# Rounded attention scores from unmasked queries and four masked copies of the keys, with the masked low parts of the queries made on GpSimd

## The chip, the cores and the metric

The kernel runs on 1 core of one Trainium2 chip. The metric is the device time of one execution in microseconds (us). The median of three runs of the kernel before is 1785.79 us. Engines are named as in the profile: PE is TensorE (PEld its weight loads), DVE is VectorE, ACT is ScalarE, POOL is GpSimd, SP issues the transfers.

## The reference

Input `x` is 32 sequences of 128 tokens by 128 features, `ctx_1024` a context of the same shape. Two layers are computed, each an attention part and an expert part with residuals:

```
x = x + xattn0(layernorm(x), ctx)     # causal self attention, cross attention, feed forward, three layernorms
x = x + moe0(layernorm(x))            # 4 layers, 4 experts, two chosen, 128 -> 512 -> 128
x = x + xattn1(ctx, ctx, layernorm(x))# cross attention
x = x + moe1(layernorm(x))            # 8 experts of 64, two chosen, and a shared one

def mha(q_in, kv_in):                 # 16 heads of 8 features
    q, k, v = q_in @ Wq + bq, kv_in @ Wk + bk, kv_in @ Wv + bv
    scores = q @ k.T / sqrt(8)        # per head, 128 x 128; causal: -1e9 above the diagonal
    return softmax(scores) @ v
```

There are three attentions, each over 32 sequences: the causal one, the cross attention of the first layer with its feed forward part, and the cross attention of the second layer.

## The kernel before

The three attentions are one function, `attention`, called with `ph` 0, 1 and 2. Each goes over 8 groups of 4 sequences (`GB = 4`, 512 tokens); `over_groups` unrolls the first and last groups and loops over the others. A group has 8 units (`UNITS`), two for each sequence, each with 8 of the 16 heads. A unit takes 64 of the 128 rows of the features, as two strips of 32 rows (`head_rows(u, r)`, r = 0 and 1) with four heads of 8 features in each strip. Units with odd numbers take the other two strips.

The scores of a unit are made twice. The exact ones stand transposed in `ST` (keys on the partitions, queries along the row; two units are held) as a sum of three products of rounded numbers, `kL QH + kH QH + kH QL`: `kH` and `kL` are the rounded keys and what rounding took away, `QH` and `QL` the same for the queries. `QH` and `QL` each hold four copies, in which copy j keeps only the features of head j of each strip (`K.head[:, j:j+1]` is the mask column), so that one matmul of 512 columns gives four heads. The rounded scores stand in `SA` (queries on the partitions, room for one unit), only from `QH` and `kH`, in eight matmuls of 128 columns (L365). VectorE takes the maximum over keys from `SA` (`maximum`, L710), TensorE adds the negative maximum to `ST` (`less_maximum`, L407), ScalarE takes the exponential into `PT` (`exps`, L626), and TensorE multiplies by the values in the next unit (`weigh`, L423).

The order on each engine is written out by hand in `body`, and engines wait for each other by counted semaphores. For unit u TensorE issues: the kL scores of u, then the rounded scores of u + 1 (`begin_rounded` waits for the maximum of u, since `SA` has room for one unit), the QH and QL scores of u, `weigh` of u - 1, `less_maximum` of u; between them the transposes and projections of the next group by unit (x transposed in u = 0, q projected in 1, k in 2, v in 5; in the second attention also the feed forward part of the group two before, `ff_turn`, `ff_up` and `ff_down` in units 4 to 7). `ff_up` of unit 6 (L461) reuses a bank that VectorE must have emptied into V (`values`, L702). In the first attention, `masked` (L346) adds causal masks to `SA` and `ST` by small matmuls.

ScalarE makes the next group's operands between the exponentials: `q_bias` in u = 1 (`qT` and its rounded copy `qF`), `k_bias` in u = 2 (`kT`, `kH`), `QH` by `q_heads` (L595) in units 1, 3, 4, 5, one copy each, `QL` by `q_lows` (L603) in units 3, 4, 5, 6. GpSimd makes `qD = qT - qF` (`q_difference`, L893) and `kL = kT - kH` (`k_difference`, L886) once a group, behind `spread(g, 2)`, and behind these come `source`, `spread(g, 3)` (it lays V out for `weigh`), the outputs and `spread(g + 1, 0)`. In the second attention `source` (L862) makes XS on GpSimd.

VectorE in unit u starts with the maximum of u + 1. In unit 3 of the first and third attention it then normalises the input of the group after next (`apply_input`, four instructions of L188, from X to XS) and reads the output projection (`read_output`, L736 or L741). In unit 5 of the second attention it does `ff_apply` (four of L188, from F to Fn), `output_stats` and `values`.

Before the first group of an attention the same steps stand in a row on ScalarE: `q_bias`, four `q_heads`, `k_bias`, four `q_lows`.

Of the kernel before, what the change touches and what calls it, by code (L numbers as in the profile page):

```python
# [25 lines left out]
P = 128  # L26
GB = 4
GT = GB * P
# [171 lines left out]
def attention_tiles(sb):  # L200

    return Names(
        XS=sb("XS", [P, 2, GB, P], F32),
        XT=sb("XT", [P, 2, GT], F32),
        CS=sb("CS", [P, 2, GB, P], F32),
        CT=sb("CT", [P, 2, GT], F32),
        qT=sb("qT", [P, GT], F32), qF=sb("qF", [P, GT], F32R), qD=sb("qD", [P, GT], F32),
        QH=sb("QH", [P, 2, 4, GT], F32R),
        QL=sb("QL", [P, 2, 4, GT], F32R),
        kT=sb("kT", [P, GT], F32),  # L210
        kH=sb("kH", [P, 2, GT], F32R),
        kL=sb("kL", [P, 2, GT], F32R),
        V=sb("V", [P, GB, P], F32),
        VE=sb("VE", [P, 2, NH, QR], F32),
        negm=sb("negm", [P, 2, HU], BF16),
        PT=sb("PT", [P, 2, HU, P], F32),
        OS=sb("OS", [P, 2, 2, P], F32),
        rden=sb("rden", [P, 2, NH], F32),
        On=sb("On", [P, 2, GB, P], F32),
        OT=sb("OT", [P, GT], F32),  # L220
        Z=sb("Z", [P, GB, P], F32), Zn=sb("Zn", [P, GB, P], F32),
        tin=short_norm_tiles(sb, "ti"), tout=short_norm_tiles(sb, "to"))


def attention(nc, block, ps, s, A, ph, NG, X, Y, W, bq, bk, bv, bo, gain, shift, next_bo, ctx_dram, K, causal, ff=None):
# [19 lines left out]
    ZEROED = 1 if ph < 2 else 2  # L245
    HE = HD + 1
    with ExitStack() as ctx:
# [5 lines left out]
        qF, qD = A.qF, A.qD  # L253
        rden, On, OT, Z, Zn, tin, tout = A.rden, A.On, A.OT, A.Z, A.Zn, A.tin, A.tout
        LEAD = 4 if ff else 2
        HEADS_AT = {1: 0, 3: 1, 4: 2, 5: 3}
        LOWS_AT = {3: 0, 4: 1, 5: 2, 6: 3}
# [40 lines left out]
        def _(pe):  # L298
# [50 lines left out]
            def begin_rounded(g, u):  # L349

                if u == 0:
                    pe.wait_ge(s.qh_ready, 4 * (G0 + g + 1))
                    pe.wait_ge(s.k_read, G0 + g + 1)
                if some(U0 + UNITS * g + u):
                    pe.wait_ge(s.max_done, U0 + UNITS * g + u)
                if causal:
                    for c in range(4):
                        masked(u, c, K.maskq, lambda r: SA[:, r, :], c == 0)

            def rounded_scores(par, u, j):  # L360

                t = tokens(u)
                for r in range(2):
                    rows = head_rows(u, r)
                    ins = pe.matmul(SA[:, r, j * P:(j + 1) * P], QH[rows, par, j, t], kH[rows, par, t],  # L365
                                    start=not causal, stop=not causal or j == 3)
                if j == 3:
                    ins.then_inc(s.sa_done, 1)

            def begin_scores(g, u):  # L370

                U = U0 + UNITS * g + u
                if u == 0:
                    pe.wait_ge(s.ql_ready, G0 + g + 1)
                    pe.wait_ge(s.kl_ready, G0 + g + 1)
# [11 lines left out]
            def both_scores(g, par, u, following):  # L387
# [3 lines left out]
                if following:  # L391
                    g1, par1, u1 = following
                    begin_rounded(g1, u1)
                    for j in range(4):
                        rounded_scores(par1, u1, j)
# [84 lines left out]
            for j in range(4):  # L480
                rounded_scores(0, 0, j)
# [79 lines left out]
        def _(act):  # L561
# [12 lines left out]
            def q_bias(g, par):  # L574
                act.wait_ge(s.q_done, G0 + g + 1)
                if some(G0 + g):
                    act.wait_ge(s.qd_ready, G0 + g)
                act.activation(qT[:, :], MA, ACT.Identity, bias=bq)
                act.activation(qF[:, :], MA, ACT.Identity, bias=bq).then_inc(s.q_ready, 1)
# [9 lines left out]

            def q_heads(g, par, heads):  # L590
# [6 lines left out]

            def q_lows(g, par, heads):
                act.wait_ge(s.qd_ready, G0 + g + 1)
                if some(U0 + UNITS * (g - 1)):  # L600
                    act.wait_ge(s.st_done, U0 + UNITS * (g - 1))
                for j in heads:
                    ins = act.activation(QL[:, par, j, :], qD[:, :], ACT.Copy, scale=K.head[:, j:j + 1])  # L603
                    if j == 3:
                        ins.then_inc(s.ql_ready, 1)
# [250 lines left out]
        def _(pool):  # L856
# [32 lines left out]
            def q_difference(g):  # L889
                pool.wait_ge(s.q_ready, G0 + g + 1)  # L890
                if some(G0 + g):
                    pool.wait_ge(s.ql_ready, G0 + g)
                pool.tensor_tensor(qD[:, :], qT[:, :], qF[:, :].bitcast(F32), ALU.subtract).then_inc(s.qd_ready, 1)  # L893
# [47 lines left out]
            q_difference(0)  # L941
            k_difference(0, 0)
            spread(0, 0, 0)
# [7 lines left out]
            def body(g, par, first, last):  # L951
# [766 lines left out]
ATT_SEMS = ("zeroed qd_ready shifted ql_ready qh_ready kl_ready k_read c_transposed ct_ready x_transposed xt_ready "  # L1718
# [200 lines left out]
```

## Time and profile before

| | |
|---|---|
| three runs | 1785.9, 1781.16, 1785.79 us; median 1785.79 |
| profiled execution | 1782.78 us, its span 1781.0 us |
| PE busy | 1634.9 us (92% of the span) |
| DVE busy | 974.7 us (55%) |
| ACT busy | 897.2 us (50%) |
| POOL busy | 677.3 us (38%) |
| mean granted TensorE clock | 0.957 of full speed |
| first attention | from about 34 to 236 us of the span |
| second attention | from about 257 to 471 us |
| third attention | from about 1432 to 1619 us |

The profile is of one execution. A row of a view in order of time has the start in us from the beginning of the span, the time in us, the engine, the line of the kernel, the operation, `out<-in` and the number of instructions merged into the row; in brackets stands the idle time of the engine ahead of it and what ended it. Matmuls are pipelined: the recorded time of one includes its way through the array, so that successive ones overlap. Tiles of the first two attentions end in `_a`, of the third in `_b`.

### The profile page before, as it was taken

What the parts mean: (1) busy time and instruction counts of PE and PEld (TensorE: products, weight loads), DVE (VectorE), ACT (ScalarE), POOL (GpSimd) and SP (SyncE); (2) the same over time, 40 slices, a digit from 0 to 9 for tenths busy, and PEclk for the clock granted to TensorE, in tenths of its full rate; (3) what the DMA queues carried; (4) which work ended last, traced back from release to release, by engine and by line L of the source; (5) the groups of instructions that cost most, each with busy time, mean ns of one, the idle gap of its engine ahead of it and who ended that gap; (6) DMA issues with size and microseconds to landing.
All of it is one profiled execution on the core that took longest, in us unless ns stands there. A gap on an engine that the chain in (4) does not pass through costs nothing. (4 is left out here: it accounts for less than half of the span.)

```text
span 1781.0 us, 42746 instructions
## 1 busy us (share of the span) xinstructions
PE 1634.9 (92%) x16282; PEld 1345.7 (76%) x16282; DVE 974.7 (55%) x3352; ACT 897.2 (50%) x1370; POOL 677.3 (38%) x847
## 2 busy tenths in 40 slices
PE   4999979999759999999999999999999899995878
PEld 2776756666538988899999999999999756664666
DVE  2675635666756656445344354454454256666675
ACT  3776747767314343443444434444444377772543
POOL 2343333445344643445433544434535323221000
PEclk9998979999869999999999999999999889997899
DMA  4000000000020000010000100000000000000000
GB/s 160 3 3 3 3 13 14 8 8 2 1 83 1 2 1 0 1 54 1 1 0 1 54 1 1 1 1 1 1 1 0 19 13 14 7 1 1 12 13 24
DMA packets 18711, 23.57 MB, mean 13 GB/s; under 512 B 1648, under 2 KB 15472, under 8 KB 17520
## 3 DMA queue, kind: packets, MB, share of 16 engines
q1 hardware_dynamic: 18544, 21.28, 3.6%
q8 instruction: 113, 1.85, 0.4%
q14 instruction: 54, 0.44, 0.1%
HBM read 19.18 MB, written 2.10 MB: 12 GB/s over the span
## 5 line engine op out<-in xcount | busy, mean ns | idle before, releaser
L1225 ACT ACTIVATE moe_HT<-ps,moe_B 128x512 f32<-128x512 f32 x512 | 340.7, 692 | 369.2 <-PE ps L1142 368.6
L1155 PEld LDWEIGHTS ps<-moe_W,moe_HT 128*128 128x128 f32 x4096 | 476.5, 192 | 16.8 <-DVE moe_ACC L1320 7.4
L1155 PE MATMUL ps<-moe_W,moe_HT 128*128 128x128 f32 x4096 | 478.1, 275 | 5.3 <-DVE moe_ACC L1320 5.3
L1320 DVE SCALAR_TENSOR_TENSOR moe_ACC<-ps,moe_G,moe_ACC 128x128 f32<-128x128 f32 x384 | 108.0, 344 | 330.3 <-POOL moe_ACC L1401 201.2
L1140 PE MATMUL ps<-moe_XH,moe_WH 128*128 128x512 f32 x512 | 215.1, 420 | 0.0
L1391 POOL TENSOR_TENSOR moe_ACC<-Y,moe_SG 128x512 f32<-128x512 f32 x32 | 33.3, 1041 | 459.2 <-DVE moe_SG L1308 446.9
L1141 PE MATMUL ps<-moe_XH,moe_WL 128*128 128x512 f32 x512 | 203.4, 397 | 0.0
L1142 PE MATMUL ps<-moe_XL,moe_WH 128*128 128x512 f32 x512 | 202.6, 396 | 0.0
L710 DVE TENSOR_REDUCE negm_a<-ps 128x8 bf16<-128x1024 f32 x128 | 156.3, 1221 | 57.8 <-PE ps L365 54.5
L1401 POOL TENSOR_TENSOR moe_ACC<-moe_ACC,moe_TB 128x512 f32<-128x512 f32 x128 | 163.6, 1278 | 15.2 <-POOL moe_TB L1397 10.1
L626 ACT ACTIVATE PT_a<-ps 128x1024 f32<-128x1024 f32 x128 | 130.9, 1023 | 71.9 <-PE ps L407 68.7
L1397 POOL TENSOR_TENSOR moe_TB<-moe_B,moe_G 128x512 f32<-128x512 f32 x128 | 134.5, 1051 | 0.0
L1142 PEld LDWEIGHTS ps<-moe_XL,moe_WH 128*128 128x128 f32 x512 | 98.1, 192 | 22.7
L1140 PEld LDWEIGHTS ps<-moe_XH,moe_WH 128*128 128x128 f32 x512 | 98.4, 192 | 16.9
L1141 PEld LDWEIGHTS ps<-moe_XH,moe_WL 128*128 128x128 f32 x512 | 98.5, 192 | 16.5
L710 DVE TENSOR_REDUCE negm_b<-ps 128x8 bf16<-128x1024 f32 x64 | 78.2, 1222 | 31.1 <-PE ps L365 29.7
L365 PE MATMUL ps<-kH_a,QH_a 32*128 32x128 f32 x1024 | 86.1, 287 | 1.6 <-DVE negm_a L710 1.6
L423 PE MATMUL ps<-PT_a,VE_a 128*32 128x128 f32 x2048 | 83.6, 280 | 4.0 <-ACT PT_a L626 2.1
L876 POOL TENSOR_TENSOR VE_a<-V_a,const 128x64 f32<-128x64 f32 x128 | 38.5, 323 | 128.1 <-PE ps L423 124.8
L1206 ACT ACTIVATE moe_XF<-ps 128x512 f32<-128x512 f32 x32 | 19.2, 599 | 132.1 <-PE ps L1117 132.1
L407 PEld LDWEIGHTS ps<-cb,negm_a 128*128 128x128 bf16 x1024 | 62.0, 99 | 25.2 <-issue 21.9
L626 ACT ACTIVATE PT_b<-ps 128x1024 f32<-128x1024 f32 x64 | 65.5, 1024 | 30.3 <-PE ps L407 28.0
(287 smaller groups left out, 3036.4 us busy)
## 6 DMA issues: line engine op xcount, KB each, us to landing
moe_W<-mw_d SPq DMA_DIRECT2D x6, 1024.0 KB, 5.8
w_first<-mw_d SPq DMA_DIRECT2D x2, 1024.0 KB, 6.1
CS_a<-ctx_d SPq DMA_DIRECT2D x8, 256.0 KB, 2.8
CS_b<-ctx_d SPq DMA_DIRECT2D x8, 256.0 KB, 2.7
out_d<-last_O SPq DMA_DIRECT2D x8, 256.0 KB, 2.2
moe_B<-mb_d SPq DMA_DIRECT2D x4, 256.0 KB, 7.1
rows<-rows_d SPq DMA_DIRECT2D x1, 896.0 KB, 6.7
const<-const_d SPq DMA_DIRECT2D x1, 670.0 KB, 4.0
```

The source lines that it names most:

```text
L365: ins = pe.matmul(SA[:, r, j * P:(j + 1) * P], QH[rows, par, j, t], kH[rows, par, t], start=not causal, stop=not causal or j == 3)
L423: ins = pe.matmul(OB[QR * j:QR * (j + 1), half * P:(half + 1) * P], VE[:, b % 2, HU * half + h, :], PT[:, u % 2, h, :], start=i == 0, stop ...
L626: act.activation(PT[:, u % 2, :, :].rearrange("p h q -> p (h q)"), ST[:, 2 * (u % 2):2 * (u % 2) + 2, :].rearrange("p a n -> p (a n)"), AC ...
L710: dve.tensor_reduce(negm[:, u % 2, :], SA.rearrange("p r (j k) -> p (r j) k", j=4), AX_X, ALU.max, negate=True).then_inc(s.max_done, 1)
L1140: pe.matmul(HB[:, c, :], WH[:, l % 2, e, f], XH[:, par, :], start=True, stop=False)
L1141: pe.matmul(HB[:, c, :], WL[:, l % 2, e, f], XH[:, par, :], start=False, stop=False)
L1142: pe.matmul(HB[:, c, :], WH[:, l % 2, e, f], XL[:, par, :], start=False, stop=True)\
L1155: ins = pe.matmul(YB[:, e % 2, b * P:(b + 1) * P], HT[:, e % 2, c, b * P:(b + 1) * P], W2[:, l % 2, e, c, :], start=c == 0, stop=c == FC - 1)
L1225: act.activation(HT[:, e % 2, c, :], HB[:, c, :], ACT.Gelu, bias=B1[:, j:j + 1])\
L1320: ins = dve.scalar_tensor_tensor(out=seq(Y, g, b) if e == E - 1 else ACC[:, par, b:b + 1, :], in0=YB[:, e % 2, b * P:(b + 1) * P].unsqueez ...
L1397: pool.tensor_tensor(TB[:, e % 2, :, :], B2[:, l % 2, e, :].unsqueeze(1).to_broadcast([P, GB, P]), G[:, par, :, e:e + 1].to_broadcast([P, ...
L1401: pool.tensor_tensor(ACC[:, par, :, :], ACC[:, par, :, :], TB[:, e % 2, :, :], ALU.add)\
```

## The change

The rounded scores take the unmasked rounded queries `qF` as weights and four masked copies of the keys, `KM`, as the moving operand: two matmuls of 512 columns for a unit where eight of 128 stood. `KM` is made on ScalarE by `key_heads` in the units in which `q_lows` and part of `q_heads` stood; `q_heads` moves to units 1, 4, 5, 6. `QL` is made on GpSimd, by four multiplications `qD` times the broadcast mask column, behind `k_difference`. `qF` gets two buffers. The waits of TensorE follow: `begin_rounded` waits for `qF` and `KM`, `begin_scores` for `kH`, `QH`, `QL` and `kL`.

```diff
-        qT=sb("qT", [P, GT], F32), qF=sb("qF", [P, GT], F32R), qD=sb("qD", [P, GT], F32),
+        qT=sb("qT", [P, GT], F32), qF=sb("qF", [P, 2, GT], F32R), qD=sb("qD", [P, GT], F32),
+        KM=sb("KM", [P, 2, 4, GT], F32R),
...
-        HEADS_AT = {1: 0, 3: 1, 4: 2, 5: 3}
-        LOWS_AT = {3: 0, 4: 1, 5: 2, 6: 3}
+        KEYS_AT = {3: (0, 1), 4: (2,), 5: (3,)}
+        HEADS_AT = {1: (0,), 4: (1,), 5: (2,), 6: (3,)}
...
                 if u == 0:
-                    pe.wait_ge(s.qh_ready, 4 * (G0 + g + 1))
-                    pe.wait_ge(s.k_read, G0 + g + 1)
+                    pe.wait_ge(s.q_ready, G0 + g + 1)
+                    pe.wait_ge(s.km_ready, 4 * (G0 + g + 1))
...
-            def rounded_scores(par, u, j):
+            def rounded_scores(par, u):
                 t = tokens(u)
                 for r in range(2):
                     rows = head_rows(u, r)
-                    ins = pe.matmul(SA[:, r, j * P:(j + 1) * P], QH[rows, par, j, t], kH[rows, par, t],
-                                    start=not causal, stop=not causal or j == 3)
-                if j == 3:
-                    ins.then_inc(s.sa_done, 1)
+                    ins = pe.matmul(SA[:, r, :], qF[rows, par, t], KM[rows, par, :, t], start=not causal, stop=True)
+                ins.then_inc(s.sa_done, 1)
...
                 if u == 0:
-                    pe.wait_ge(s.ql_ready, G0 + g + 1)
+                    pe.wait_ge(s.k_read, G0 + g + 1)
+                    pe.wait_ge(s.qh_ready, 4 * (G0 + g + 1))
+                    pe.wait_ge(s.ql_ready, QL_SIGNALS * (G0 + g + 1))
                     pe.wait_ge(s.kl_ready, G0 + g + 1)
...
+            def key_heads(g, par, heads):
+                act.wait_ge(s.k_read, G0 + g + 1)
+                if some(U0 + UNITS * (g - 1)):
+                    act.wait_ge(s.max_done, U0 + UNITS * (g - 1))
+                for j in heads:
+                    act.activation(KM[:, par, j, :], kT[:, :], ACT.Copy, scale=K.head[:, j:j + 1])\
+                       .then_inc(s.km_ready, 1)
...
             q_bias(0, 0)
+            k_bias(0, 0)
+            key_heads(0, 0, range(4))
             q_heads(0, 0, range(4))
-            k_bias(0, 0)
-            q_lows(0, 0, range(4))
...
+                    if u in KEYS_AT and not last:
+                        key_heads(g + 1, 1 - par, KEYS_AT[u])
                     if u in HEADS_AT and not last:
-                        q_heads(g + 1, 1 - par, (HEADS_AT[u],))
-                    if u in LOWS_AT and not last:
-                        q_lows(g + 1, 1 - par, (LOWS_AT[u],))
+                        q_heads(g + 1, 1 - par, HEADS_AT[u])
...
+            def q_lows(g, par):
+                pool.wait_ge(s.qd_ready, G0 + g + 1)
+                if some(U0 + UNITS * (g - 1)):
+                    pool.wait_ge(s.st_done, U0 + UNITS * (g - 1))
+                for j in range(4):
+                    pool.tensor_tensor(QL[:, par, j, :], qD[:, :], K.head[:, j:j + 1].to_broadcast([P, GT]),
+                                       ALU.mult).then_inc(s.ql_ready, 1)
...
-            q_difference(0)
+            q_difference(0, 0)
             k_difference(0, 0)
+            q_lows(0, 0)
             spread(0, 0, 0)
...
-                    q_difference(g + 1)
+                    q_difference(g + 1, 1 - par)
                     k_difference(g + 1, 1 - par)
+                    q_lows(g + 1, 1 - par)
```

## Rows read from the trace of the kernel before

**Rows 1.** Engines' busy us (and instructions) in the three attentions, by windows, summed
```profile
sum 602.50, PE 583.55 PEld 403.50 DVE 386.09 ACT 419.28 POOL 221.24; mean PE 194.52 PEld 134.50 DVE 128.70 ACT 139.76 POOL 73.75
```

**Rows 2.** TensorE in order of time, a unit of the third attention
```profile
1478.25 0.50 PE L385 MATMUL ps<-QH_b,kL_b 32*128 32x512 f32 x2
...
1478.65 0.27 PE L365 MATMUL ps<-kH_b,QH_b 32*128 32x128 f32 x2
...
1479.14 0.65 PE L423 MATMUL ps<-PT_b,VE_b 128*32 128x128 f32 x16
```

**Rows 3.** The same view, the last unit of the third attention
```profile
1616.69 0.50 PE L385 MATMUL ps<-QH_b,kL_b 32*128 32x512 f32 x2
...
1617.58 0.53 PE L423 MATMUL ps<-PT_b,VE_b 128*32 128x128 f32 x12
```

**Rows 4.** The same view, a unit of the first attention, with masks
```profile
103.54 0.51 PE L385 MATMUL ps<-QH_a,kL_a 32*128 32x512 f32 x2
...
104.70 0.32 PE L423 MATMUL ps<-PT_a,VE_a 128*32 128x128 f32 x4
```

**Rows 5.** The same view, the last unit of the first attention
```profile
233.85 0.49 PE L385 MATMUL ps<-QH_a,kL_a 32*128 32x512 f32 x2
...
234.98 0.32 PE L423 MATMUL ps<-PT_a,VE_a 128*32 128x128 f32 x4
```

**Rows 6.** GpSimd's costliest groups by line, all of the span
```profile
L1391 POOL TENSOR_TENSOR moe_ACC<-Y,moe_SG 128x512 f32<-128x512 f32 x32 | 33.3, 1041 | 459.2 <-DVE moe_SG L1308 446.9
```

**Rows 7.** In order of time, the beginning of the third attention
```profile
1428.71 1.28 POOL L886 TENSOR_TENSOR kL_b<-kT_b,kH_b 128x512 fp32r<-128x512 f32 x1 [2.47 <-ACT kH_b L588]
...
1433.14 0.47 PE L365 MATMUL ps<-kH_b,QH_b 32*128 32x128 f32 x2 [0.79 <-DVE negm_b L710]
```

**Rows 8.** In order of time, GpSimd and VectorE in unit 3, third attention
```profile
1492.66 1.27 POOL L886 TENSOR_TENSOR kL_b<-kT_b,kH_b 128x512 fp32r<-128x512 f32 x1 [2.14 <-ACT kH_b L588]
...
1492.97 1.05 DVE L188 TENSOR_SCALAR XS_b<-X,ti_mv_b,ti_rs_b 128x128 f32 x1
```

**Rows 9.** VectorE alone, the same unit and the next
```profile
1492.97 1.82 DVE L188 TENSOR_SCALAR XS_b<-X,ti_mv_b,ti_rs_b 128x128 f32 x4
...
1495.30 1.21 DVE L710 TENSOR_REDUCE negm_b<-ps 128x8 bf16<-128x1024 f32 x1
```

**Rows 10.** TensorE, where unit 5 of that group begins
```profile
1496.48 0.50 PE L385 MATMUL ps<-QH_b,kL_b 32*128 32x512 f32 x2
```

**Rows 11.** VectorE and GpSimd at the end of the second attention
```profile
492.71 1.42 DVE L188 TENSOR_SCALAR Fn<-F,tf_mv,tf_rs 128x128 f32<-128x128 f32 x1
...
492.79 1.26 POOL L916 TENSOR_TENSOR YS<-Zn_a,rows 128x512 f32<-128x512 f32 x1
```

**Rows 12.** VectorE among the experts
```profile
542.60 1.13 DVE L112 SCALAR_TENSOR_TENSOR moe_t_y<-moe_t_b,moe_t_y 128x4 f32<-128x4 f32 x1
...
543.77 0.97 DVE L107 SCALAR_TENSOR_TENSOR moe_t_a<-moe_t_y 128x4 f32<-128x4 f32 x1
```

**Rows 13.** GpSimd in the same stretch
```profile
542.43 1.29 POOL L1401 TENSOR_TENSOR moe_ACC<-moe_ACC,moe_TB 128x512 f32<-128x512 f32 x1
...
543.68 1.04 POOL L1397 TENSOR_TENSOR moe_TB<-moe_B,moe_G 128x512 f32<-128x512 f32 x1
```

**Rows 14.** VectorE's maximum of unit 5, first attention
```profile
123.12 1.21 DVE L710 TENSOR_REDUCE negm_a<-ps 128x8 bf16<-128x1024 f32 x1
```

**Rows 15.** TensorE, where unit 5 of that group begins
```profile
124.85 0.50 PE L385 MATMUL ps<-QH_a,kL_a 32*128 32x512 f32 x2
```

**Rows 16.** GpSimd in unit 3, second attention
```profile
378.19 1.27 POOL L886 TENSOR_TENSOR kL_a<-kT_a,kH_a 128x512 fp32r<-128x512 f32 x1
```

**Rows 17.** VectorE in unit 5 of that group
```profile
381.53 1.11 DVE L188 TENSOR_SCALAR Fn<-F,tf_mv,tf_rs 128x128 f32<-128x128 f32 x4
...
384.39 0.69 DVE L702 TENSOR_TENSOR V_a<-ps,rows 128x512 f32<-128x512 f32 x1 [0.98 <-PE ps L330]
```

**Rows 18.** TensorE's ff_up in unit 6 of that group
```profile
385.76 1.12 PE L461 MATMUL ps<-YT,wf 128*128 128x512 f32 x2
```

More of the change, by code:

```diff
@@ L245, in attention @@
     ZEROED = 1 if ph < 2 else 2
+    QL_SIGNALS = 4
     HE = HD + 1
@@ L252, in attention @@
         QH, QL, kL, V, VE, negm, PT, OS = A.QH, A.QL, A.kL, A.V, A.VE, A.negm, A.PT, A.OS
-        qF, qD = A.qF, A.qD
+        qF, qD, KM = A.qF, A.qD, A.KM
         rden, On, OT, Z, Zn, tin, tout = A.rden, A.On, A.OT, A.Z, A.Zn, A.tin, A.tout
         LEAD = 4 if ff else 2
-        HEADS_AT = {1: 0, 3: 1, 4: 2, 5: 3}
-        LOWS_AT = {3: 0, 4: 1, 5: 2, 6: 3}
+        KEYS_AT = {3: (0, 1), 4: (2,), 5: (3,)}
+        HEADS_AT = {1: (0,), 4: (1,), 5: (2,), 6: (3,)}
         if ph == 0:
@@ L393, in both_scores @@
                     begin_rounded(g1, u1)
-                    for j in range(4):
-                        rounded_scores(par1, u1, j)
+                    rounded_scores(par1, u1)
                 scores(par, u, 1)
@@ L479, in _ @@
             begin_rounded(0, 0)
-            for j in range(4):
-                rounded_scores(0, 0, j)
+            rounded_scores(0, 0)
             def body(g, par, first, last):
@@ L577, in q_bias @@
                     act.wait_ge(s.qd_ready, G0 + g)
+                if some(U0 + UNITS * (g - 1)):
+                    act.wait_ge(s.max_done, U0 + UNITS * (g - 1))
                 act.activation(qT[:, :], MA, ACT.Identity, bias=bq)
-                act.activation(qF[:, :], MA, ACT.Identity, bias=bq).then_inc(s.q_ready, 1)
+                act.activation(qF[:, par, :], MA, ACT.Identity, bias=bq).then_inc(s.q_ready, 1)
             def k_bias(g, par):
@@ L588, in k_bias @@
                 act.activation(kH[:, par, :], MA, ACT.Identity, bias=bk).then_inc(s.k_read, 1)
+            def key_heads(g, par, heads):
+                act.wait_ge(s.k_read, G0 + g + 1)
+                if some(U0 + UNITS * (g - 1)):
+                    act.wait_ge(s.max_done, U0 + UNITS * (g - 1))
+                for j in heads:
+                    act.activation(KM[:, par, j, :], kT[:, :], ACT.Copy, scale=K.head[:, j:j + 1])\
+                       .then_inc(s.km_ready, 1)
             def q_heads(g, par, heads):
@@ L596, in q_heads @@
                        .then_inc(s.qh_ready, 1)
[L598 to L605, printed above, removed]
             def os_copy(g, b):
@@ L887, in k_difference, with q_difference @@
                     .then_inc(s.kl_ready, 1)
-            def q_difference(g):
+            def q_difference(g, par):
                 pool.wait_ge(s.q_ready, G0 + g + 1)
                 if some(G0 + g):
-                    pool.wait_ge(s.ql_ready, G0 + g)
-                pool.tensor_tensor(qD[:, :], qT[:, :], qF[:, :].bitcast(F32), ALU.subtract).then_inc(s.qd_ready, 1)
+                    pool.wait_ge(s.ql_ready, QL_SIGNALS * (G0 + g))
+                pool.tensor_tensor(qD[:, :], qT[:, :], qF[:, par, :].bitcast(F32), ALU.subtract).then_inc(s.qd_ready, 1)
+            def q_lows(g, par):
+                pool.wait_ge(s.qd_ready, G0 + g + 1)
+                if some(U0 + UNITS * (g - 1)):
+                    pool.wait_ge(s.st_done, U0 + UNITS * (g - 1))
+                for j in range(4):
+                    pool.tensor_tensor(QL[:, par, j, :], qD[:, :], K.head[:, j:j + 1].to_broadcast([P, GT]),
+                                       ALU.mult).then_inc(s.ql_ready, 1)
             def ff_output(f):
@@ L1715, in _ @@
             over_groups(pool, NG, body)
-ATT_SEMS = ("zeroed qd_ready shifted ql_ready qh_ready kl_ready k_read c_transposed ct_ready x_transposed xt_ready "
+ATT_SEMS = ("zeroed km_ready qd_ready shifted ql_ready qh_ready kl_ready k_read c_transposed ct_ready x_transposed xt_ready "
             "q_done q_ready k_done "
```

## The prediction

> **What bounds the kernel now.** I read the profile in this order: the busy time of the engines in the three attention stretches (in the sum of the three, the reader is to see TensorE busy for 583.6 of 602.5 us, ScalarE 419, VectorE 386, GpSimd 221) [rows 1]; then single units of work on TensorE in order of time; then VectorE and GpSimd beside them. The experts between and behind the attentions are untouched and left out. The change lies in the 24 groups of eight units, eight groups for each attention.
>
> A unit on TensorE is kL scores, rounded scores of the next unit, QH and QL scores, weigh, less_maximum, and whatever else is due. In [rows 2] kL begins at 1478.25 and weigh (L423) at 1479.14: 0.89 us. The last unit of an attention has no next unit, so no rounded scores, and it takes 1616.69 to 1617.58, again 0.89 [rows 3]. So the eight matmuls of L365 lie wholly under the other scores there; they use the other 64 rows of the array. In the first attention, with causal masks, it is 103.54 to 104.70 = 1.16 with them [rows 4] and 233.85 to 234.98 = 1.13 without [rows 5].
>
> **The change part by part.**
> Fewer matmuls: eight of 128 columns become two of 512 in each of 192 units. Worth nothing in the second and third attention [rows 2, 3]. In the 63 causal units that have them it is 0.03 at most [rows 4, 5]; I take 0.025, -1.6 us in all. The two new ones are shaped as the kL pair, which takes 0.50 from start to end, so it would end near 1478.76, while the old eight end at 1478.65 + 0.27 = 1478.92 [rows 2]. So the maximum may begin 0.16 earlier; bounds 0 and 0.16 a unit, and it helps only where VectorE was waiting for it. I book 0.
>
> ScalarE: four masked keys replace four masked low parts of the queries, of one shape, and the counts by unit stay 1, 2, 2, 2, 1 in units 1, 3, 4, 5, 6. Nothing.
>
> GpSimd gets four multiplications of 128x512 by a broadcast column in each group, 96 in all. The nearest row is L1391, full times innermost broadcast, 1.04 us [rows 6]; the upper bound is the plain difference at 1.27 [rows 8]. One that follows without a wait begins about 0.04 before the recorded end of the last (543.68 against 542.43 + 1.29) [rows 13], so I take 1.00 each: 4.0 us after each k_difference. GpSimd has the room (221 of 602) [rows 1], and TensorE wants QL only at the next group's unit 0, some 10 us later. Queued behind them are source, spread(g, 3) and output; spread(g, 3) is wanted at unit 7, with over 3 us to spare. That cost would be hidden, but for VectorE.
>
> VectorE: apply_input, four L188 instructions of 128x128, from X to XS, stands in unit 3 and meets the difference. In [rows 8] kL_b runs 1492.66 to 1493.93, and the first L188, begun at 1492.97, lasts 1.05, to 1494.02. All four take 1.82 [rows 9], so the other three follow 0.26 apart. The first is held until GpSimd's instruction ends, the others run free. This happens in 12 groups: 47.9 us, then every group, to 1564.2, six each in the first and third attention. Now nothing is queued on GpSimd behind kL that meets the other three. After the change q_lows is.
>
> What then? In [rows 11] two L188 in a row meet two GpSimd instructions in a row: the second lasts 1.42 and is held through L916 (492.79 to 494.05), though it was queued at 492.71. In [rows 12, 13] GpSimd's L1401 ends at 543.72 and L1397 follows without a break; VectorE's L112, held from 542.60, gets in between and ends at 543.73, and the next one, at 543.77, lasts 0.97, nearly to the end of L1397. So the engines take turns. The second, third and fourth L188 then end behind the first, second and third q_lows: 3 x 1.00 + 0.08 after kL ended, where they ended at 1492.97 + 1.82 = 1494.79, 0.86 after it. VectorE is 2.25 us late (2.9 if an instruction is 1.27; 0 if VectorE keeps its turn; 4.0 if it never gets one).
>
> Behind them stand read_output and the maximum of unit 5. In the third attention that maximum runs 1495.30 to 1496.51 [rows 9] and TensorE begins unit 5 at 1496.48 [rows 10], whose rounded scores must wait for it, with QH, QL and all else in order behind them: no slack. Late max: 2.25, less at most 0.1 in other groups; 5 x 2.2, and 2.05 in the first group, where no read_output stands between: 13.1 us. In the first attention the maximum ends at 123.12 + 1.21 = 124.33 [rows 14] and unit 5 begins at 124.85 [rows 15]: slack 0.5 less 0.05 for the semaphore. 6 x 1.78 = 10.7 us.
>
> Second attention: XS is made on GpSimd there, but ff_apply, also four L188, comes in unit 5 of four groups. kL ends at 379.46 [rows 16], q_lows then runs to 383.4, source to 384.7. The L188 from 381.53 [rows 17] would end behind the third, the fourth, source and a spread, at about 385.05 instead of 382.64; the statistics (some 0.85) and V (0.69) follow, and V ends at 386.6 instead of 385.08 [rows 17]. ff_up, which waits for V, begins at 385.76 now [rows 18]: 0.85 late, 4 groups, 3.4 us (0 to 6).
>
> Beginnings: today QL is made on ScalarE and ready before TensorE needs it. TensorE waits for the first maximum until 1433.14, with unit 0's kL scores done before that [rows 7]. The new order puts k_bias ahead of the masked heads (I take 0.3), so the difference ends at 1428.71 + 1.28 - 0.3 = 1429.7 [rows 7], and q_lows ends at 1433.7. kL begins at 1433.75, and the rest follows not at 1433.14 but after it: 0.6 + about 0.3 (kL no longer lies under the wait) = 0.9, twice. In the first attention the masks stand ahead too, and I take 0.3. Together 2.1 us (0 to 5, the upper end with instructions of 1.27).
>
> Sum: -1.6 + 13.1 + 10.7 + 3.4 + 2.1 = +27.7. The profiled execution took 1782.78, so 1810.5. The three runs have their median 3.0 above it, within their own spread (1781.16 to 1785.9); I say 1811.
>
> **The rivals.**
> The engines don't take turns; VectorE's queued L188 run together. For it: only one row shows two queued L188 held in a row [rows 11]. Against it: that row, and the turns in [rows 12, 13]. Left are -1.6 + 2.1 and under 1 us more: 1784. The Trainium skill, SBUF — State Buffer, "Who interferes with whom", states a lock on a shared port pair that whoever issues first holds for its whole instruction; read by the recorded starts, that would let the second L188 of unit 3, queued ahead of any q_lows, through, and give this rival's time. The trace at 492.71 disagrees with that reading: the one with the earlier start was held.
>
> VectorE never gets in between while q_lows is queued without waits. The first then ends 4.08 after kL and the rest 0.77 later, 4.0 late instead of 2.25: 1.75 x 12 = 21 more, 1832. Against it [rows 12, 13].
>
> The maximum begins 0.16 earlier, so L188 begins earlier and one of the four escapes ahead of kL. Now it begins 0.3 behind kL's start [rows 8], so it should miss by 0.15. One turn less: -1.0 x 12, 1799.
>
> Faster: the rounded scores are on TensorE's path after all, and their end, 0.16 earlier, shortens every unit. It decides where the loop of rounded scores (0.67 from kL to their end) [rows 2], maximum (1.21) [rows 9] and two semaphores is longer than TensorE's own work in a unit, which a unit with nothing else in it comes near. 0.16 x 189 = 30, with the beginnings, and no turns: 1755. Against: [rows 2, 3], and most units hold other matmuls too.
>
> **How the numbers follow.** Turns as forecast 0.64, with 1811; never in between 0.10 (1832); one escapes 0.08 (1799); no turns 0.13 (1784); faster 0.05 (1755). About 0.3% (5.4 us) is what a measurement of this kernel can tell from no change. Slower: 0.82; same 0.13; faster 0.05. The range takes in the q_lows at 1.27 (+0.7 x 12 + 3 + 3 = 1825), the escape and a share of the starved case above; below it stops short of the case without turns: 1792 to 1828. The forecast's own range is 1803 to 1825.
>
> **What would show it.** L188 of XS: all four about 1.0 to 1.1 us in 12 groups, some 4.1 us from the first to the last, or 1.82 as now. TensorE's rounded scores (new line of L365) waiting for the maximum L710 some 2 us in unit 5 of those groups, 24 us in all. QL multiplications near 1.04 on GpSimd. kL to weigh still 0.89. ff_up waiting for V in the second attention. The first kL scores of each attention released by GpSimd. I am wrong if the three later L188 still follow 0.26 apart, if the multiplication costs far from 1.04, or if the score block itself changes length.

## The result, and the profile after

The changed kernel takes 1828.0 us (median of 4 runs, 1824.9 to 1831.8); the kernel before, beside it, 1784.8 (4 runs, 1781.2 to 1785.9). The ratio is 1.0249, 95% interval 1.0227 to 1.0271: slower by some 43 us, where the prediction had 25 (1811) and an upper end at 1828. The direction and the place were right; the size was short by two fifths.

The profiled execution has a span of 1823.0 us (before 1781.0). Its mean granted clock is 0.948 of full speed, where it was 0.957. The page of the changed kernel, its first part (busy us, share of the span, number of instructions):

```profile
span 1823.0 us, 40558 instructions
...
PE 1650.8 (91%) x15130; PEld 1338.7 (73%) x15130; DVE 1007.7 (55%) x3352; ACT 898.1 (49%) x1370; POOL 771.8 (42%) x943
```

The changed kernel, VectorE and then GpSimd in order of time in unit 3 of a group of the third attention (start, length, engine, line, operation; in brackets the idle time before it and who ended that). They answer to [rows 8, 9]:

```profile
1520.75 4.20 DVE L188 TENSOR_SCALAR XS_b<-X,ti_mv_b,ti_rs_b 128x128 f32 x4
1524.87 0.68 DVE L742 TENSOR_TENSOR Z_b<-ps,rows 128x512 f32<-128x512 f32 x1
1525.47 1.21 DVE L711 TENSOR_REDUCE negm_b<-ps 128x8 bf16<-128x1024 f32 x1
```
```profile
1520.60 1.27 POOL L887 TENSOR_TENSOR kL_b<-kT_b,kH_b 128x512 fp32r<-128x512 f32 x1 [2.19 <-ACT kH_b L590]
1521.83 4.03 POOL L901 TENSOR_TENSOR QL_b<-qD_b,const 128x512 fp32r<-128x512 f32 x4
```

The four L188 last 4.20 us where they lasted 1.82 [rows 9]. The second and third of them, and the fourth, as the same view has them in narrow stretches:

```profile
1521.87 2.08 DVE L188 TENSOR_SCALAR XS_b<-X,ti_mv_b,ti_rs_b 128x128 f32 x2
...
1523.87 1.08 DVE L188 TENSOR_SCALAR XS_b<-X,ti_mv_b,ti_rs_b 128x128 f32 x1
```

Each L188 ends 1.00 us behind the last and 0.08 behind the end of a GpSimd instruction, the fourth at 1524.95: 3 x 1.00 + 0.08 behind the end of the difference (1521.87), which is the turn-taking as it was forecast. In the 12 groups the four take 3.93 to 4.20 us. GpSimd meanwhile loses nothing: four multiplications in 4.03 us. So the maximum of unit 5 (L711) ends at 1526.68.

The changed kernel, TensorE in that unit 5; it answers to [rows 10] and to [rows 2] for the work inside:

```profile
1524.45 0.51 PE L387 MATMUL ps<-QH_b,kL_b 32*128 32x512 f32 x2
1526.73 0.50 PE L367 MATMUL ps<-KM_b,qF_b 32*128 32x512 f32 x2 [1.77 <-DVE negm_b L711]
1526.74 0.50 PE L387 MATMUL ps<-QH_b,kH_b 32*128 32x512 f32 x2
...
1527.41 1.08 PE L424 MATMUL ps<-PT_b,VE_b 128*32 128x128 f32 x16
1528.43 1.03 PE L408 MATMUL ps<-cb,negm_b 128*128 128x128 bf16 x8
1529.25 1.82 PE L332 MATMUL ps<-wa,CT_b 128*128 128x128 f32 x8
1531.00 0.50 PE L387 MATMUL ps<-QH_b,kL_b 32*128 32x512 f32 x2
```

The rounded scores wait for the maximum, as forecast: they begin 2.28 us behind the kL scores, 1.77 of which TensorE stands idle. But what follows is slow too: weigh takes 1.08 us where it takes 0.65 in [rows 2]. The same stretch by windows (length; busy time and count for PE, PEld, DVE, ACT, POOL; granted clock; DMA share and GB/s) shows why:

```profile
1524.50:1526.70 2.20, 0.46 (x3) 0.14 (x2) 2.20 (x4) 1.91 (x3) 2.20 (x5) 1.00 0.00 0
1526.70:1528.00 1.30, 1.27 (x18) 0.86 (x22) 1.16 (x3) 0.00 (x0) 0.95 (x1) 0.74 0.00 0
1528.00:1530.00 2.00, 2.00 (x23) 1.62 (x16) 0.50 (x1) 0.50 (x1) 0.00 (x0) 0.50 0.00 0
1530.00:1531.00 1.00, 1.00 (x6) 0.88 (x5) 0.00 (x0) 1.00 (x2) 0.00 (x0) 0.64 0.00 0
```

TensorE stood still at the full clock; behind the wait the granted clock is 0.50, which is 1.2 of 2.4 GHz, and comes back before the next unit. The wait costs once as idle time and once more as slow work. The prediction had only the first.

How long each unit 5 is, from its kL scores to the next unit's, worked out from the starts of L387 (L385 before), in us:

| unit 5 of | before | after |
|---|---|---|
| first attention, groups 0 to 5 | 3.23 each | 7.17, 6.07, 6.45, 6.41, 4.84, 6.41 |
| third attention, groups 0 to 5 | 2.97 to 3.06 | 4.66, 6.46, 6.55, 6.57, 6.55, 6.54 |

Summed, the first attention's six units grew by 18.0 us (and unit 6 behind them by 0.7), the third's by 19.1: 37.8 of the 42.0 by which the two spans differ. The forecast for both was 23.8.

In the second attention there is one loss and one gain in the four groups with ff_apply. Unit 6 grew from 3.20 to about 4.25 in three of them and to 3.28 in the last: 3.3 us, where 3.4 were forecast. The changed kernel, GpSimd, VectorE and TensorE there, answering to [rows 16, 17, 18]:

```profile
426.86 4.04 POOL L901 TENSOR_TENSOR QL_a<-qD_a,const 128x512 fp32r<-128x512 f32 x4
```
```profile
428.34 3.88 DVE L188 TENSOR_SCALAR Fn<-F,tf_mv,tf_rs 128x128 f32<-128x128 f32 x4
...
432.92 0.67 DVE L703 TENSOR_TENSOR V_a<-ps,rows 128x512 f32<-128x512 f32 x1
```
```profile
433.74 1.10 PE L462 MATMUL ps<-YT,wf 128*128 128x512 f32 x2 [1.02 <-DVE V_a L703]
```

The four L188 of Fn take 3.88 us, V is late, and ff_up waits 1.02 us. This shorter wait brings no slow work: L462 takes 1.10 for two, where [rows 18] have 1.12.

Unit 4 of the same groups, though, shrank from 3.38 to 2.72 us, 2.6 us in all, which the prediction did not have. The kernel before, ScalarE and then TensorE in unit 3 and 4 of such a group:

```profile
404.99 0.71 ACT L595 ACTIVATE QH_a<-qT_a,const 128x512 fp32r<-128x512 f32 x1
406.88 0.72 ACT L603 ACTIVATE QL_a<-qD_a,const 128x512 fp32r<-128x512 f32 x1 [1.18 <-POOL qD_a L893]
407.51 0.37 ACT L612 ACTIVATE OS_a<-ps 128x256 f32<-128x256 f32 x1
```
```profile
407.93 0.44 PE L432 MATMUL ps<-const,OS_a 128*128 128x128 f32 x2 [0.45 <-ACT OS_a L612]
```

ScalarE's low copy stood still for GpSimd's difference, the copy of the output was queued behind it, and TensorE waited 0.45 us for that. With the keys' copies in that place, the changed kernel's ScalarE runs on:

```profile
423.96 1.32 ACT L597 ACTIVATE KM_a<-kT_a,const 128x512 fp32r<-128x512 f32 x2
425.48 0.39 ACT L613 ACTIVATE OS_a<-ps 128x256 f32<-128x256 f32 x1 [0.20 <-PE ps L424]
```

The beginnings: the first kL scores of the three attentions start 1.7 to 2.4 us later, released by GpSimd in the third:

```profile
1455.56 0.79 PE L387 MATMUL ps<-QH_b,kL_b 32*128 32x512 f32 x2 [2.08 <-POOL QL_b L901]
```

and unit 0 behind them is 1.4 to 1.6 us shorter (5.32 to 3.83; 5.62 to 4.21 and 4.03), as its maximum is ready by then: 1.8 us in all. From the last unit of the second attention to the context's first transposes of the third, mostly experts, 948.3 us became 951.2. In the ten executions of other kernels below it is 948.7 to 954.0, so the 2.9 us can't be put down to the change.

### The profile page after: what moved, and what is told of

It reads as the page before. It is cut to its first block and busy times, and to the rows that moved or that the text cites. A ratio compares the mean times of both kernels' runs of the same rounds, so it can differ in the third digit from the quotient of the medians.

```text
span 1823.0 us, 40558 instructions
## 1 busy us (share of the span) xinstructions
PE 1650.8 (91%) x15130; PEld 1338.7 (73%) x15130; DVE 1007.7 (55%) x3352; ACT 898.1 (49%) x1370; POOL 771.8 (42%) x943
## 5 line engine op out<-in xcount | busy, mean ns | idle before, releaser
L1402 POOL TENSOR_TENSOR moe_ACC<-Y,moe_SG 128x512 f32<-128x512 f32 x32 | 33.3, 1042 | 461.1 <-DVE moe_SG L1319 448.8
L711 DVE TENSOR_REDUCE negm_a<-ps 128x8 bf16<-128x1024 f32 x128 | 155.8, 1217 | 51.9 <-PE ps L367 50.7
L711 DVE TENSOR_REDUCE negm_b<-ps 128x8 bf16<-128x1024 f32 x64 | 78.1, 1220 | 29.9 <-PE ps L367 28.4
L408 PE MATMUL ps<-cb,negm_a 128*128 128x128 bf16 x1024 | 82.3, 226 | 0.0
```

The lines of the kernel that those rows point to most:

```text
L408: ins = pe.matmul(st_bank(u, r)[:, j * P:(j + 1) * P], negm[:, u % 2, 4 * r + j:4 * r + j + 1].to_broadcast([P, P]), K.identb, start=False ...
L711: dve.tensor_reduce(negm[:, u % 2, :], SA.rearrange("p r (j k) -> p (r j) k", j=4), AX_X, ALU.max, negate=True).then_inc(s.max_done, 1)
```

## The experiments

Experiments 1 to 4, 5 to 8, and 9 and 10 each shared their runs of the kernel before, whose medians were 1784.9, 1782.5 and 1785.3 us; across these sets the ratios are compared, not the times.

**1. The lows alone.** The kernel before with `q_lows` moved to GpSimd and nothing else.

```diff
-                    if u in LOWS_AT and not last:
-                        q_lows(g + 1, 1 - par, (LOWS_AT[u],))
...
                     k_difference(g + 1, 1 - par)
+                    q_lows(g + 1, 1 - par)
```

> The kernel before, with only the low parts of the queries moved to GpSimd behind k_difference; the rounded scores stay eight matmuls of QH and kH. Theory (GpSimd's four multiplications and VectorE's four normalisations of unit 3 take turns, TensorE waits some 2.2 us in unit 5 of 12 groups and then runs at half clock for 3.4 us): nearly all of the slowdown is here, ratio to before 1.020 to 1.027, unit 5 of groups 1, 2, 3, 5 of the first attention about 6.4 us and of groups 1 to 5 of the third about 6.5 us. Rival (the new shape of the rounded scores, or their 512-column matmuls beside the others, costs the time): ratio 0.997 to 1.003 and unit 5 as before, 3.2 and 3.0 us.

Measured: 1832.6 us, ratio 1.0277 (1.0241 to 1.0312), just above the range expected. Unit 5 is 6.50 to 7.81 us in five of the six groups of the first attention (4.98 in one) and 6.51 to 6.64 in five of the third (5.04 in the first group). TensorE in one of them:

```profile
1557.94 0.50 PE L385 MATMUL ps<-QH_b,kL_b 32*128 32x512 f32 x2
1560.23 0.33 PE L365 MATMUL ps<-kH_b,QH_b 32*128 32x128 f32 x2 [1.79 <-DVE negm_b L698]
...
1560.92 1.08 PE L423 MATMUL ps<-PT_b,VE_b 128*32 128x128 f32 x16
```

The whole slowdown, slow weigh included, comes with this half of the change. Unit 4 of the second attention falls to 2.72 here too: that gain is QL leaving ScalarE.

**2. The rounded scores alone.** The changed kernel with `q_lows` back on ScalarE; so that ScalarE has room, the keys' copies are made only for the first two groups of each attention, and the later groups read those.

```diff
-                    if u in KEYS_AT and not last:
+                    if u in KEYS_AT and first:
                         key_heads(g + 1, 1 - par, KEYS_AT[u])
...
+                    if u in LOWS_AT and not last:
+                        q_lows(g + 1, 1 - par, (LOWS_AT[u],))
```

> The new rounded scores (two matmuls of qF and KM) with the low parts of the queries back on ScalarE. So that ScalarE's load stays that of before, the masked keys are made only for the first two groups of each attention and read by the later groups as they stand (the maxima of those groups are then not theirs, the work on the other engines is the same). Theory: 0.996 to 1.001 of before, from 0.02 to 0.03 us less in each masked unit, kL to weigh otherwise unchanged, the maximum beginning 0.16 us earlier. Rival (the shape costs the time): 1.01 or more.

Measured: 1805.9 us, ratio 1.0111 (1.0073 to 1.0150), which the expectation missed. The steady units do what was expected: the causal ones are 0.02 to 0.03 us shorter (3.23 to 3.20, 2.67 to 2.65), the others are as before to 0.02, but for unit 2 of two groups of the third attention (0.06 longer) and unit 4 of four groups of the second (3.38 to 3.23). Most of the loss is in the beginnings, which this experiment lengthened itself, with twelve copies on ScalarE ahead of the first scores where the kernel before has eight. TensorE at the beginning of the third attention:

```profile
1443.60 0.80 PE L368 MATMUL ps<-KM_b,qF_b 32*128 32x512 f32 x2 [0.56 <-issue]
1448.61 0.79 PE L388 MATMUL ps<-QH_b,kL_b 32*128 32x512 f32 x2 [4.21 <-ACT QL_b L614]
```

The first kL scores of the first attention come 6.3 us later than before, and units 4 and 5 of the first groups, where ScalarE has the extra copies, are up to 1.5 us longer; the stretch of the experts is 4 us longer too. So the experiment shows that the new matmuls cost nothing in the loop; as a measure of half the change its total is of no use.

**3. The lows later.** The changed kernel with `q_lows` behind the fourth block's `spread` in the first and third attention: the same work, but not in front of the L188 of XS.

```diff
-                    q_lows(g + 1, 1 - par)
+                    if ph == 1:
+                        q_lows(g + 1, 1 - par)
...
                 spread(g, par, 3)
+                if ph != 1 and not last:
+                    q_lows(g + 1, 1 - par)
```

> The changed kernel, with the four multiplications behind spread(g, 3) instead of behind k_difference in the first and third attention; the second is left. Theory: the three later normalisations of unit 3 follow 0.26 us apart again, TensorE's waits in unit 5 vanish and with them the falls of the clock behind them: 0.997 to 1.003 of before. Rival (GpSimd's 4 us a group are themselves too much, or QL comes too late for the next group): over 1.01, with TensorE waiting at the next group's unit 0 or for V's layout.

Measured: 1789.3 us, ratio 1.0022 (1.0006 to 1.0039). VectorE and GpSimd in unit 3 of a group:

```profile
1525.38 1.96 DVE L188 TENSOR_SCALAR XS_b<-X,ti_mv_b,ti_rs_b 128x128 f32 x4
```
```profile
1525.22 1.27 POOL L887 TENSOR_TENSOR kL_b<-kT_b,kH_b 128x512 fp32r<-128x512 f32 x1 [2.14 <-ACT kH_b L590]
...
1528.85 4.04 POOL L901 TENSOR_TENSOR QL_b<-qD_b,const 128x512 fp32r<-128x512 f32 x4
```

Unit 5 is back at 3.20 to 3.22 and at 2.97 to 3.06 in all twelve groups.

**4. XS earlier.** The changed kernel with GpSimd untouched and VectorE's `apply_input` in unit 2.

```diff
-                    if u == 3 and ahead:
+                    if u == 2 and ahead:
                         apply_input(g + 2, par)
```

> The changed kernel, with VectorE's normalisation of the input of the group after next moved from unit 3 to unit 2, ahead of the differences; GpSimd's order and work are untouched. Theory (the meeting of the two engines costs the time, not GpSimd's load or the lateness of what is queued behind it): 0.997 to 1.005 of before. Rival (spread and source, 4 us later, cost the time): as the changed kernel, 1.02 or more.

Measured: 1788.7 us, ratio 1.0029 (1.0012 to 1.0045). All four L188 pass ahead of the difference:

```profile
1520.82 1.11 DVE L188 TENSOR_SCALAR XS_b<-X,ti_mv_b,ti_rs_b 128x128 f32 x4
```

Unit 5 is 3.20 and 2.96 to 3.09. Experiments 3 and 4 take the meeting away from either side, with the work of both engines kept, and both give back about 39 us. Together with 1 they settle the cause.

**5 and 6. One and two lows in front.** Experiment 3 with N = 1, or 2, of the four multiplications left in front of `spread`.

```diff
-                    q_lows(g + 1, 1 - par)
+                    q_lows(g + 1, 1 - par, range(4) if ph == 1 else range(N))
...
                 spread(g, par, 3)
+                if ph != 1 and not last:
+                    q_lows(g + 1, 1 - par, range(N, 4))
```

> The changed kernel, but of the four multiplications of the low parts only the first stands ahead of the fourth block's V in the 1st and 3rd attention; the other three stand behind it (as all four do in e3_lows_later). Both theories: one turn delays VectorE by 0.75 us, so its maximum of unit 5 is late by 0.3 us in the 1st attention (0.45 is slack there) and by 0.7 in the 3rd. Theory 'wait plus half clock': what a stall costs beside itself appears only where TensorE's granted clock falls behind it; with so short a wait I expect the clock to stay and unit 5 to be 3.5 us (1st) and 3.7 (3rd), 6 us in all over e3_lows_later's 1789: 1795. Rival 'every wait of this kind brings the half clock': unit 5 is 4.8 to 5 us and the whole 1810. Rival 'the turns are taken by whole groups, not one for one': unit 5 is 6.5 as in the changed kernel, 1825, or 3.2/3.0 as in e3, 1789.

> As e5, with two multiplications ahead of the fourth block's V and two behind it. Turns delay VectorE by 1.5 us; the wait in unit 5 is 1.05 us (1st attention) and 1.45 (3rd). Wait alone: unit 5 is 4.25 and 4.4 us, +15 us over e3's 1789: 1804. Wait and half clock in all 12 groups: unit 5 is 5.5 and 5.7, another +14: 1818. The rows of TensorE behind the wait (0.214 us from one 128-column group of four to the next at half clock, 0.107 at full) tell which, and the per-group lengths of unit 5 give the price of the clock at this length of wait.

Measured: 1791.5 us, ratio 1.0043 (1.0028 to 1.0058), with one; 1801.2, ratio 1.0095 (1.0071 to 1.0119), with two. With one, unit 5 is 3.25 to 3.38 in the first attention and 3.30 to 3.57 in the third; with two, 3.99 to 4.13 and 3.96 to 4.29, but for one group of 5.71. Against experiment 3 that is 0.05 to 0.18 and 0.33 to 0.51 us more with one, 0.8 to 0.9 and 1.0 to 1.2 with two: a little less than expected, and without slow work behind the wait in 23 groups of 24. TensorE itself stands idle for less than that, as it has the kL scores to do first: 0 and up to 0.33 us with one, 0.44 to 0.58 and 0.72 to 1.09 with two. TensorE with two in front, in the odd group and in the one after it:

```profile
1512.71 0.50 PE L387 MATMUL ps<-QH_b,kL_b 32*128 32x512 f32 x2
1514.30 0.50 PE L367 MATMUL ps<-KM_b,qF_b 32*128 32x512 f32 x2 [1.09 <-DVE negm_b L711]
...
1516.47 2.02 PE L332 MATMUL ps<-wa,CT_b 128*128 128x128 f32 x8
...
1539.29 0.51 PE L387 MATMUL ps<-QH_b,kL_b 32*128 32x512 f32 x2
1540.83 0.50 PE L367 MATMUL ps<-KM_b,qF_b 32*128 32x512 f32 x2 [1.04 <-DVE negm_b L711]
...
1542.53 1.11 PE L332 MATMUL ps<-wa,CT_b 128*128 128x128 f32 x8
```
```profile
1512.71:1518.42 5.71, 4.62 (x42) 3.42 (x41) 3.22 (x5) 3.67 (x6) 3.23 (x4) 0.74 0.00 0
1539.29:1543.57 4.28, 3.24 (x42) 2.24 (x41) 3.16 (x5) 2.79 (x4) 3.19 (x3) 1.00 0.01 4
```

The two idle times differ by 0.05 us (1.09 and 1.04); the units differ by 1.43, and so do the clocks, 0.74 and 1.00. This prices the clock by itself, within one execution.

**7. The wait filled.** The changed kernel, in which TensorE does something while it waits: the kL scores of unit 5 are issued six more times (first attention) or eight more (third) in the groups that make XS, each overwritten by the next (the new argument closes the accumulation).

```diff
+                if u == 5 and ph != 1 and after_next(g):
+                    for _ in range(8 if ph == 2 else 6):
+                        scores(par, u, 0, True)
                 scores(par, u, 0)
```

> The changed kernel, with TensorE given work in the wait of unit 5 and nothing else touched: the pair of matmuls kL x QH of unit 5 is issued 6 times more in the 1st attention and 8 times more in the 3rd ahead of its own (each overwritten by the next, so the result stands), 1.3 and 1.8 us of work where TensorE waited 1.8 and 2.2. GpSimd, VectorE, ScalarE and the wait for unit 5's maximum stay as they are. Theory 'the clock falls because TensorE stood still': the granted clock stays at 1.00 behind the maximum, unit 5 is 5.2 us instead of 6.5, and the kernel is 12 to 14 us faster than the changed one although it does more: 1814. Rival 'unit 5 is long for another cause (VectorE or ScalarE late behind the turns too)': unit 5 stays at 6.4 to 6.6 and the time at 1828. Rival 'the half clock is granted whatever TensorE does in that stretch': rows behind the maximum are still at half clock, 1828 or above.

Measured: 1804.9 us, ratio 1.0127 (1.0096 to 1.0158). VectorE is held as in the changed kernel:

```profile
1528.45 4.18 DVE L188 TENSOR_SCALAR XS_b<-X,ti_mv_b,ti_rs_b 128x128 f32 x4
...
1533.16 1.21 DVE L714 TENSOR_REDUCE negm_b<-ps 128x8 bf16<-128x1024 f32 x1
```

and TensorE, with its rounded scores still due only at the end of that maximum (1534.37), does this:

```profile
1532.13 2.34 PE L387 MATMUL ps<-QH_b,kL_b 32*128 32x512 f32 x18
1534.42 0.50 PE L367 MATMUL ps<-KM_b,qF_b 32*128 32x512 f32 x2
...
1535.09 0.64 PE L427 MATMUL ps<-PT_b,VE_b 128*32 128x128 f32 x16
...
1537.16 0.49 PE L387 MATMUL ps<-QH_b,kL_b 32*128 32x512 f32 x2
```
```profile
1532.13:1537.16 5.03, 5.03 (x57) 3.67 (x56) 3.92 (x6) 2.80 (x4) 3.23 (x5) 1.00 0.01 3
```

From kL to the rounded scores it is 2.29 us, as in the changed kernel (2.28), but weigh takes 0.64 again, the clock is 1.00, and the unit is 5.03 us instead of 6.55. In the first attention it is 4.86 instead of 6.41. By the ratios, a kernel that issues useless matmuls is some 22 us faster than the same kernel without them. The expected 12 to 14 us was too little. Of the 23.3 us between the two spans, unit 5 and what is right behind it gave 16.6. Another 7.8 come from the last unit of the fourth group of the first attention and the first two of the fifth (5.14, 7.52 and 3.81 us to 2.26, 3.21 and 3.17), where the loop over the middle groups jumps back; 2.5 from the stretch of the experts, less 3.6 lost elsewhere. I can't put these down to the filled waits. At the jump the changed kernel's TensorE stands still for nothing that the profile shows, and then works at half clock; here it doesn't. The first two rows are of the changed kernel, the third of this one:

```profile
149.62 0.80 PE L387 MATMUL ps<-QH_a,kL_a 32*128 32x512 f32 x2 [2.82 <-issue]
144.49:160.96 16.47, 11.83 (x154) 7.75 (x153) 7.01 (x23) 5.18 (x7) 2.68 (x6) 0.69 0.01 3
```
```profile
138.74:147.38 8.64, 8.61 (x153) 5.65 (x152) 6.42 (x22) 5.07 (x7) 2.07 (x6) 1.00 0.00 0
```

That standstill is in all the other traces of this document too, 2.8 to 4.3 us long, with 6.8 to 13.7 us at half clock about and behind it. In the changed kernel the only transfer within it is one packet of the instruction queue; whether TensorE waited for its own instructions is not shown.

**8. The kernel before, its first low one unit later.** Only the order of ScalarE's copies, with the same number in every unit.

```diff
-        HEADS_AT = {1: 0, 3: 1, 4: 2, 5: 3}
-        LOWS_AT = {3: 0, 4: 1, 5: 2, 6: 3}
+        HEADS_AT = {1: (0,), 3: (1, 2), 5: (3,)}
+        LOWS_AT = {4: (0, 1), 5: (2,), 6: (3,)}
```

> The kernel before, only the order of ScalarE's copies changed: the heads 1 and 2 of the queries in unit 3 and the lows 0 and 1 in unit 4, where before head 1 and low 0 stood in unit 3 and head 2 and low 1 in unit 4 (the same number of copies in every unit). Theory 'the 2nd attention's unit 4 was 3.38 us because ScalarE's first low copy waited for the difference on GpSimd with the output copy behind it': unit 4 falls to 2.73 in groups 11 to 14, 4 x 0.65 = 2.6 us, 1782.2 against 1784.8 (ratio 0.9985). Rival 'unit 4 gained by the shorter rounded scores': unit 4 stays at 3.38 and the ratio is 1.000.

Measured: 1780.8 us, ratio 0.9989 (0.9976 to 1.0002). Unit 4 of the four groups is 2.72 us as expected, so the wait for the difference was the cause of the 0.65; the total agrees with 2.6 us, but can't be told from no change by the times alone.

**9 and 10. Put together.** The changed kernel's work in another order: `q_lows` as in experiment 3; in the second attention the difference and the first low ahead of the feed-forward's root and `source` behind the first block's `spread`; in the beginnings two lows ahead of the keys' difference, and three heads on ScalarE while it waits for the keys. Experiment 10 moreover makes two of the first masked keys on VectorE.

```diff
+                if not last:
+                    q_difference(g + 1, 1 - par)
+                    if ph == 1:
+                        q_lows(g + 1, 1 - par, (0,))
                 if ff and some(g - 2):
                     short_root(pool, s.lf, g - 3, tff, K.eps, K.power)
                 if not last:
-                    q_difference(g + 1, 1 - par)
...
-            k_difference(0, 0)
-            q_lows(0, 0)
+            q_lows(0, 0, (0, 1))
+            k_difference(0, 0)
+            q_lows(0, 0, (2, 3))
...
+            q_heads(0, 0, range(3))
             k_bias(0, 0)
             key_heads(0, 0, range(4))
-            q_heads(0, 0, range(4))
+            q_heads(0, 0, (3,))
```

> The changed kernel with its work kept and only GpSimd's and ScalarE's order mended. 1st and 3rd attention: the four multiplications of the lows behind the fourth block's V (as e3_lows_later). 2nd attention: the first of them and the query's difference ahead of the feed-forward's root, in GpSimd's idle 2 us, the next group's source behind the first block's V, so that nothing of GpSimd's meets VectorE's Fn in unit 5. Beginnings: GpSimd makes two lows while it waits for the keys, ScalarE three heads of the queries. Theory: unit 5 of 1st and 3rd attention 3.20 and 2.97 to 3.06; in the 2nd unit 4 2.72 and unit 6 back from 4.25 to 3.20 (4 x 0.65 us below before); each beginning 1 to 1.5 us below before; causal units 0.02 shorter: 1784.8 - 2.6 - 3.6 - 3 = 1776. Rival, that the changed kernel's parts cost something more that e3 also paid (1789 against a sum of 1784): 1780 to 1782.

> As e9_rearranged, and in the three beginnings VectorE, idle there, makes the third and fourth masked copy of the keys. If the first rounded scores wait for ScalarE's copies, they start 1.2 us earlier in each of the three beginnings and the kernel is 2 to 3.6 us below e9; if the first exact scores wait for GpSimd's lows instead, it is level with e9.

Measured: 1778.8 us, ratio 0.9971 (0.9959 to 0.9983), for 9; 1783.0, ratio 0.9985 (0.9972 to 0.9997), for 10. In 9 the four L188 of Fn take 1.28 us, unit 6 is 3.20 and unit 4 2.73 in the second attention; the first kL scores of the first attention begin at 33.3, where they began at 33.6. It beats the kernel before by 0.3% and the changed one by 2.7%; its time lies between the expectation (1776) and the rival (1780 to 1782). Experiment 10, expected level with 9 or 2 to 3.6 us below it, is 4 us above: its first groups are longer (unit 1 of the first group 5.81 us against 3.27, of the second attention's first 5.37 against 3.30). Such long units move about between the first groups of nearly all these kernels, the one before too (5.82 in one). They are units at half clock. Unit 1 of the second attention's first group, in 9 and then in 10:

```profile
259.58:262.88 3.30, 3.30 (x35) 1.89 (x35) 1.23 (x1) 1.51 (x3) 0.00 (x0) 0.87 0.16 47
```
```profile
264.26:269.63 5.37, 5.37 (x36) 2.70 (x35) 1.23 (x1) 1.73 (x3) 0.00 (x0) 0.50 0.12 36
```

TensorE comes into each attention at half clock, and the unit is long or short as that ends behind it or within it. The 5.82 us of the kernel before stand in the half clock behind the standstill that experiment 7 shows. What makes the clock come back a unit later in one kernel than in another stays open.

## Why the prediction was right in its direction and short in its size

- **Turns between VectorE and GpSimd.** Right in place, order and length: four L188 in 4.20 us, the last 3.08 behind the end of the difference, in the 12 groups named. (VectorE's lateness of 2.25 us should read 3.08 - 0.86 = 2.22 there.) Experiments 3 and 4 remove the meeting from either side and unit 5 is as before. The Trainium skill, SBUF — State Buffer, "Who interferes with whom", calls the shared port pair an exclusive lock; the trace agrees that VectorE is held for the whole of GpSimd's instruction (1.00 us from one end to the next). With both queued, the turn changed at every instruction. The rivals of no turns and of VectorE never getting in have nothing for them, nor has the one escape: the first L188 began 0.15 us behind the difference (1520.75 and 1520.60), where it began 0.3 behind before.
- **What the lateness costs TensorE.** This is the step that failed. The sum had it as the wait alone, 2.2 and 1.78 us a group, 23.8 together. The wait was sized well: experiment 7, which has the wait's length without the slow clock, puts what it adds to a unit at 5.03 - 3.06 = 1.97 us in the third attention and 4.86 - 3.23 = 1.63 in the first. With 1.69 in the third's first group that is 5 x 1.97 + 1.69 + 6 x 1.63 = 21.3 us. The other 37.1 - 21.3 = 15.8 us is the missing term: behind the wait the clock is at half, which adds 6.55 - 5.03 = 1.52 us and 6.41 - 4.86 = 1.55 us, or near that, in ten of the twelve groups (2.4 in the first, of 7.17 us, where the half clock lasts longer, and 1.3 in the second, of 6.07); in the two others (4.84 and 4.66) the clock held.
- **Second attention.** The late V cost 3.3 us of 3.4 forecast. "ScalarE: nothing" was wrong by 2.6 us of gain: I counted its copies by unit, but not what each of them waits for. Experiments 1 and 8 show it.
- **GpSimd.** Multiplications at 1.04 us, 1.00 from one to the next, as taken; hidden but for VectorE.
- **Fewer matmuls.** 0.02 to 0.03 us for a causal unit and nothing elsewhere, as taken.
- **Beginnings.** 1.8 us against 2.1: the first scores came later than thought, but the first maximum was then no longer waited for.
- **The sum.** It was -1.6 + 13.1 + 10.7 + 3.4 + 2.1 = 27.7. With what the two traces show it is about -1.2 + 37.1 + 0.7 + 3.3 - 2.6 + 1.8 = 39.1, and 2.9 more in the stretch of the experts make the 42.0 between the spans. What those 2.9 are stays open; the changed code touches nothing there, and in the other kernels that stretch also moved by a few us.

The range ended at 1828 since its widest case was a costlier q_lows. It had no case in which a wait costs more than its own length.

## What to carry to other kernels

Where a change lets one engine hold another, ask in what unit the held one is next waited for, and price that wait twice: once as its length, and once as the slow work behind it if it is as long as the ones that brought TensorE's clock to half here. A queued block of uniform GpSimd instructions in front of short VectorE instructions is best moved out of their way; here that alone was worth 39 us, and leaving one of the four in front gave back nearly as much (ratios 1.0022 and 1.0043 to the kernel before). And where an instruction changes place on an in-order engine, look at what it waits for as well as at how long it takes.

## What the runs showed of the hardware

- **A clock that falls behind a wait.** By the time that TensorE stood idle in unit 5, with work before and after: 0 to 0.33 us (one low in front) was followed by no fall, 0.44 to 1.09 (two) by one in 12 groups, and 1.19 to 1.77 (four) by one in 10 of 12. The length alone doesn't decide it: 1.09 had a fall and 1.05 had none in experiment 6, 1.19 had one and 1.30 and 1.41 had none in the changed kernel. In nine of the ten the fall comes 0.5 to 1.6 us after TensorE has resumed (in unit 5 above weigh, 0.7 us behind the wait, is the first that is slow), in the first group within the wait. So the unit that waited looks slow for no reason in its own rows: the windows' clock column is what tells. The Trainium skill, TensorE: Matmul & The Clock Gate, "What's actually happening", has a gate that sets the clock by how busy TensorE was lately, at one of two levels; the two levels and the fall behind idle time agree with the trace.
- **Useless matmuls that pay.** Filling the waits kept the clock at 1.00 in all 12 groups and took 16.6 us from them. The kernel was 1.2% faster than with the same waits left empty (ratios 1.0127 and 1.0249 to the kernel before), but 7.8 us of that are the standstill at the loop's jump, which was not there in that execution.
- **Turns.** With GpSimd issuing 1.00 us apart, each L188, which follow 0.26 us apart when free, takes 1.08 and ends 0.08 behind GpSimd's; GpSimd is not slowed (4.03 us for four against 4.04 in experiment 3, where no L188 runs beside them).
